# Attention on one core: front work of the next group ahead of the probabilities' transposes on TensorE, its copies ahead of the probabilities' copy on ScalarE

## The diff under test

On TensorE the values, both halves of the keys and the transposes of the raw rows come ahead of the transposes of the probabilities in their slot instead of behind them, and the quadratic form comes behind the probabilities' transposes instead of ahead of them, so that it now follows the first half of the keys and waits until that half has been read from bank 0. The second half of the keys, not the first, now waits until VectorE has used the quadratic form. On ScalarE the copies of all these units come ahead of the copy of the probabilities. VectorE multiplies and sums the quadratic form later: the multiplication after the row maxima of s = 2, the sum in s = 3.

```diff
--- before.py
+++ after.py
@@ -509,9 +509,9 @@
                                         t["ident32"][:, :])
                 last.then_inc(front_done, 1)
 
-            def quadratic(G, q4):
-
-                pe.wait_ge(front_read, before(G - 2, RAW) + 1)
+            def quadratic(G, q4, behind):
+
+                pe.wait_ge(front_read, before(G - 2, behind) + 1)
                 for s in range(GS):
                     last = pe.matmul(ps_f[:, 0, s * ED:(s + 1) * ED], eT[:, q4, s * P:(s + 1) * P], a["c"][:, :],
                                      start=True, stop=True)
@@ -529,7 +529,7 @@
             def keys(G, par, k):
 
                 wait(pe, front_read, before(G - 1, k))
-                if k == K0 and is_seq((G + 1) * GS):
+                if k == K2 and is_seq((G + 1) * GS):
                     pe.wait_ge(z_times_e, G + 2)
                 for u in range(2):
                     r = slice(u * ED, (u + 1) * ED)
@@ -551,13 +551,14 @@
 
                 nxt, raw = is_seq((g + 1) * GS), is_seq((g + 2) * GS)
                 if s == 0 and is_seq(g * GS):
-                    return [None, lambda: values(g, par), None]
+                    return [lambda: values(g, par), None, None]
                 if s == 1 and nxt:
                     return [lambda: turn_normal(g + 1), (lambda: turn_raw(g + 2, par)) if raw else None, None]
                 if s == 2 and nxt:
-                    return [(lambda: quadratic(g + 2, (q4 + 2) % 4)) if raw else None, lambda: keys(g + 1, 1 - par, K0), None]
+                    return [lambda: keys(g + 1, 1 - par, K0), None,
+                            (lambda: quadratic(g + 2, (q4 + 2) % 4, K0)) if raw else None]
                 if s == 3 and nxt:
-                    return [None, lambda: keys(g + 1, 1 - par, K2), None]
+                    return [lambda: keys(g + 1, 1 - par, K2), None, None]
                 return [None] * 3
 
             def slot(g, s, q4):
@@ -584,6 +585,8 @@
                     mix(s % 2, par if s > 1 else 1 - par, (s - 2) % GS).then_inc(mixed, 1)
                 if front[0]:
                     front[0]()
+                if front[1]:
+                    front[1]()
                 if is_seq(n - 1):
                     b = (s + 1) % 2
                     pe.wait_ge(exped, n)
@@ -591,8 +594,8 @@
                     for q in range(H):
                         last = pe.transpose(ps_p[:, q // HP, q % HP * P:(q % HP + 1) * P], lg[:, b, q, :], t["ident32"][:, :])
                     last.then_inc(p_turned, 1)
-                if front[1]:
-                    front[1]()
+                if front[2]:
+                    front[2]()
                 if is_seq(n - 2):
                     wait(pe, h2_done, n - 2)
                     e_cols = slice((s - 2) % GS * P, ((s - 2) % GS + 1) * P)
@@ -603,8 +606,6 @@
                         last = pe.matmul(ps_y[:, 0:DM], oT[:, s % 2, k * P:(k + 1) * P], a["wo"][:, k, :],
                                          start=False, stop=k == DT - 1)
                     last.then_inc(projected, 1)
-                if front[2]:
-                    front[2]()
 
             def mix(b, vpar, vs):
 
@@ -638,13 +639,13 @@
             def front0():
                 turn_raw(0, 0)
                 turn_weights(0)
-                quadratic(0, 0)
+                quadratic(0, 0, RAW)
                 turn_weights(1)
                 turn_weights(2)
                 turn_normal(0)
                 turn_raw(1, 1)
-                quadratic(1, 1)
                 keys(0, 0, K0)
+                quadratic(1, 1, K0)
                 keys(0, 0, K2)
                 for n in range(3, 9):
                     turn_weights(n)
@@ -685,13 +686,13 @@
 
                 nxt, raw = is_seq((g + 1) * GS), is_seq((g + 2) * GS)
                 if s == 0 and is_seq(g * GS):
-                    return [None, lambda: copy_values(g, par, V0), lambda: copy_values(g, par, V1)]
+                    return [lambda: copy_values(g, par, V0), lambda: copy_values(g, par, V1)]
                 if s == 1 and nxt:
                     return [lambda: copy_normal(g + 1, 1 - par)] + ([lambda: copy_raw(g + 2, (q4 + 2) % 4)] if raw else [])
                 if s == 2 and nxt:
-                    return [None, lambda: copy_keys(g + 1, 1 - par, K0), lambda: copy_keys(g + 1, 1 - par, K1)]
+                    return [lambda: copy_keys(g + 1, 1 - par, K0), lambda: copy_keys(g + 1, 1 - par, K1)]
                 if s == 3 and nxt:
-                    return [None, lambda: copy_keys(g + 1, 1 - par, K2), lambda: copy_keys(g + 1, 1 - par, K3)]
+                    return [lambda: copy_keys(g + 1, 1 - par, K2), lambda: copy_keys(g + 1, 1 - par, K3)]
                 return []
 
             def slot(g, s, q4):
@@ -709,14 +710,12 @@
                     act.wait_ge(mixed, n - 1)
                     wait(act, o_normed, n - 2)
                     act.copy(inv_T[:, :], ps_o[:, DT * P:2 * DT * P]).then_inc(inv_copied, 1)
-                if front and front[0]:
-                    front[0]()
+                for unit_read in front:
+                    unit_read()
                 if is_seq(n - 1):
                     act.wait_ge(p_turned, n)
                     wait(act, mixed, n - 2)
                     act.copy(pT[:, b, :, :].rearrange("p (u q) j -> p u (q j)", u=2), ps_p[:, :, :]).then_inc(p_copied, 1)
-                for unit_read in front[1:]:
-                    unit_read()
 
             def front0():
                 copy_raw(0, 0)
@@ -837,8 +836,6 @@
                                       a["bias"][:, :, :, :].rearrange("p u q j -> p u (q j)"), ALU.add).then_inc(biased, 1)
                 if is_seq(n - 3):
                     dve.bn_stats(bn2[:, m, :], h2[:, n - 3, :]).then_inc(stats2, 1)
-                if s == 2 and is_seq(n + 2 * GS):
-                    multiply_z(g + 2, par)
                 if is_seq(n - 2):
                     dve.wait_ge(inv_copied, n - 1)
                     wait(dve, projected, n - 3)
@@ -849,6 +846,8 @@
                 if s == 0 and is_seq(n + GS):
                     normalise(g + 1, 1 - par)
                 if s == 2 and is_seq(n + 2 * GS):
+                    multiply_z(g + 2, par)
+                if s == 3 and is_seq(n + 2 * GS):
                     sum_variance(g + 2)
 
                 if is_seq(n - 3):
```

## What the kernel has to compute

```python
def _L0_attn_ref(x, mask, W_qk, W_v, W_out, b_out, conv):   # x: layernorm(h), 64 x 128 x 256
    qk = x @ W_qk
    q, k = jnp.split(qk, 2, axis=-1)
    v = x @ W_v
...
    dots = jnp.einsum('bhid,bhjd->bhij', q, k) * SCALE       # 8 heads, 64 wide
...
    attn = jax.nn.softmax(dots + bias[None], axis=-1)
    out = jnp.einsum('bhij,bhjd->bhid', attn, v)             # 8 heads, 32 wide
    out = out.transpose(0, 2, 1, 3).reshape(b, n, h * dv)
    return out @ W_out + b_out
h = h + _L0_attn_ref(_layernorm(h, axis=-1), ...)
h = h + _L0_ffn_ref(_layernorm(h, axis=-1), ...)
```

## The kernel as it stood

| | |
|---|---|
| median of 3 runs | 1030.02 us (1027.47 to 1032.55) |
| the profiled execution: time, span | 1029.48 us, 1027.3 us |
| mean granted TensorE clock over the span | 0.974 of full speed |
| busy over the span: PE, ACT, DVE | 90%, 68%, 78% |
| busy in the 60 us from 200 to 260 us: PE, ACT, DVE | 54.77, 49.75, 46.51 us |

### Profiler output for the unedited kernel

How to read it: one execution, slowest core, us unless ns; L and a number is a source line. 1 busy time by engine, 2 the same in 40 slices (tenths; PEclk the granted TensorE clock), 3 DMA queues, 4 the chain that set the end, 5 groups by cost and what they waited for, 6 DMA issues and landing times.

```text
span 1027.3 us, 17910 instructions
## 1 busy us (share of the span) xinstructions
PE 924.0 (90%) x5800; PEld 535.5 (52%) x5800; DVE 799.8 (78%) x1116; ACT 695.0 (68%) x1534; POOL 159.9 (16%) x203
## 2 busy tenths in 40 slices
PE   5779999999899999983999999999979999499998
PEld 4445555555555555551444444444424444288887
DVE  3656777777677777774677769999979999978885
ACT  2368888888788888880333338888869999624332
POOL 4322222222222221000000003333310000000000
PEclk9999999999899999996999999999989999699999
DMA  7000000000000000001576687888845656747762
GB/s 237 6 6 27 27 27 27 26 27 27 26 26 26 26 27 22 21 22 41 179 248 236 226 281 260 288 281 287 278 149 196 200 196 210 266 164 240 241 219 78
DMA packets 62132, 138.60 MB, mean 135 GB/s; under 512 B 22208, under 2 KB 33792, under 8 KB 61952
## 3 DMA queue, kind: packets, MB, share of 16 engines
q1 hardware_dynamic: 59600, 135.64, 38.3%
q0 software_dynamic: 2048, 2.10, 1.1%
q10 hardware_dynamic: 432, 0.22, 0.1%
HBM read 65.59 MB, written 68.16 MB: 130 GB/s over the span
## 4 chain that ended last, share of the span: by engine, by line
PE 31%; DMA 6%; ACT 6%; issue 4%; DVE 3%; POOL 2%; SPq 1%; DVEq 0%; ACTq 0%; POOLq 0%
PE ps_c L1536 18%; PE ps_c L1182 12%; DMA work<-gate_scratch 6%; POOL work L1276 2%; ACT work L1238 2%; ACT work L1235 2%; ACT wgate_hl L1241 1%; DVE big L1314 1%; SPq L1095 1%; ACT big L1208 0%; DVE xq_hl L1383 0%; ACT work L1214 0%; DMA work<-work 0%; ACT wgate_hl L1219 0%; DVE wgate_hl L1356 0%
## 5 line engine op out<-in xcount | busy, mean ns | idle before, releaser
L1536 PE MATMUL ps_c<-xq_hl,wup_hl 128*128 (+1 forms) x1152 | 255.7, 382 | 8.8 <-DVE amax L1309 4.4
L705 ACT ACTIVATE lg<-lg,row_max 128x128 f32<-128x128 f32 x512 | 198.3, 395 | 1.7 <-issue 1.7
L1536 PEld LDWEIGHTS ps_c<-xq_hl,wup_hl 128*128 128x128 f16 x1152 | 111.8, 98 | 151.8 <-DVE amax L1309 10.3
L1182 PE MATMUL ps_c<-wdown_hl,work 128*128 128x256 f16 x1152 | 128.3, 275 | 7.5 <-DVE work L1390 7.5
L1536 PE MATMUL ps_c<-xq_hl,wgate_hl 128*128 (+1 forms) x576 | 126.8, 384 | 7.0 <-DVE xq_hl L1294 7.0
L1182 PEld LDWEIGHTS ps_c<-wdown_hl,work 128*128 128x128 f16 x1152 | 113.8, 99 | 22.0 <-issue 7.8
L1204 ACT COPY big<-ps_c 128x1536 f32<-128x1536 f32 x32 | 46.0, 1438 | 100.1 <-PE ps_c L1536 100.1
L836 DVE TENSOR_TENSOR lg<-ps_scores,pos_bias 128x1024 f32<-128x1024 f32 x64 | 78.4, 1225 | 42.5 <-PE ps_scores L574 39.6
L717 ACT COPY pT<-ps_probs 128x1024 f32<-128x1024 f32 x64 | 64.8, 1012 | 59.5 <-PE ps_probs L592 59.5
L592 PE MATMUL ps_probs<-ident,lg 128*128 128x128 f32 x512 | 71.6, 284 | 34.9 <-ACT lg L705 34.9
L1248 ACT CAST work<-xq_hl 128x1536 f16<-128x1536 int16 x32 | 47.1, 1472 | 82.7 <-DVE xq_hl L1383 82.7
(11 more groups left out here) (180 smaller groups left out, 1384.2 us busy)
## 6 DMA issues: line engine op xcount, KB each, us to landing
gate_scratch<-big SPq DMA_DIRECT2D x32, 768.0 KB, 3.4
work<-gate_scratch SPq DMA_DIRECT2D x32, 768.0 KB, 4.3
level_scratch<-work SPq DMA_DIRECT2D x32, 384.0 KB, 2.4
work<-level_scratch SPq DMA_DIRECT2D x32, 384.0 KB, 3.4
qu_scratch<-work SPq DMA_DIRECT2D x32, 384.0 KB, 2.5
xq_hl<-qu_scratch SPq DMA_DIRECT2D x16, 768.0 KB, 5.6
h_scratch<-big SPq DMA_DIRECT2D x16, 512.0 KB, 2.6
xq_hl<-h_scratch SPq DMA_DIRECT2D x16, 512.0 KB, 6.3
```

The costliest lines, as they stand in the source:

```text
L705: last = act.activation(lg[:, b, q, :], lg[:, b, q, :], ACT.Exp, bias=row_max[:, b, q:q + 1], accum_out=sums[:, b, q:q + 1])
L1182: last = pe.matmul(ps_c[b % 2][:, s // 2, s % 2 * DM:(s % 2 + 1) * DM], o_hl[:, b % 2, xh, k * GT + s * P:k * GT + (s + 1) * P], t["wdown" ...
L1536: last = pe.matmul(ps[:, f, :], w[:, wh, k, cols], xq[:, xh, k, tok], start=i == 0, stop=i == len(terms) - 1)
```

## On the chip

Run time went down by 2.6%.

The changed kernel took 1002.66 us (1000.65 to 1004.83, 4 runs) against 1029.73 us (4 runs): a ratio of 0.9736, 95% interval 0.9704 to 0.9769, 27 us less. The profiled execution spans 998.5 us instead of 1027.3 us. The feed-forward layer's first instruction (`x_tok`) starts at 448.5 us instead of 476.4 us, so 27.9 us of the 28.8 us are won in or before the attention.

A forecast was written before the change was run, and what follows sets the result against it. TensorE and ScalarE were taken to wait for each other in turn in the attention. A 31 us ceiling less 6 to 8 us of new small waits left 23 us over 16 groups: 1007 us predicted, range 999 to 1020 us.

The forecast's parts named there:

- ceiling: Attention, TensorE's waits for exponentials: 0.50 us a slot over 62 slots, 31 us, the most the change could gain.
- new small waits: Attention slots: ScalarE's work and VectorE's row maxima come close behind TensorE's; 0.1 us a slot, 6 to 8 us off the gain.
- The slot s = 2: Third slot of a group: TensorE has no such wait for exponentials there, only the order changes, no gain expected.
- The slower way: Attention: front's copies end after the transposes, probabilities 0.4 us later in three slots a group, near 1047 us; slower: chance 0.05.
- The clock: TensorE, now resting less: a longer stretch at a lower granted clock would eat only part of the gain; no size given.

## Afterwards

### Why the prediction was right

**The main cause.** Before the change TensorE transposed the probabilities as soon as their exponentials were done, having waited for them in three slots of four, and ScalarE then waited for the transposes. The front's matmuls and copies stood behind those waits in both engines' order. Ahead of them they fill the waits: in the 240 us from 130 to 370 us TensorE's idle time for exponentials fell from 18.5 to 1.4 us, and a group of four slots from 25.34 to 23.64 us, 1.70 us. That is 27 us over 16 groups, and the kernel went from 1029.73 to 1002.66 us. The match is closer than it should be, since two smaller terms nearly cancel, 2.8 us more won in one irregular group and 1.9 us lost in the prologue (both below). With both engines' orders changed except at s = 2, the third slot of a group, and in the prologue the kernel took 1000.67 us; with TensorE's alone 1020.11 us; with ScalarE's alone 1056.75 us. So neither order brings the gain by itself: -9 and +27 us apart, -29 us together.

**The sum.** The prediction gave 23 us for the gain: a ceiling of 31 us, TensorE's waits for exponentials over 62 slots, less 6 to 8 us for new small waits of 0.1 us a slot. The mechanism was right and the gain 4 us larger: the deduction is the term that was mis-sized. By its own rate it was 6 us, and the sum took 8 us. In a regular group TensorE waited 0.75 + 0.74 + 0.31 = 1.80 us before and won 1.70 us, so the new small waits are 0.1 us a group and not 0.4 us. The ceiling was some 3 us too high for regular groups (1.80 us over 15.5 groups is 28 us), because the 18.5 us hold one wait of 2.58 us. Two terms were left out:

- Before, TensorE's granted clock fell to 0.50 after this wait and the group took 29.53 us; after, the same place had a wait of 1.36 us, the clock stayed at 1.00 and the group took 25.07 us. That is 4.46 - 1.70 = 2.8 us more than a regular group won. It is what one execution of each kernel shows.
- The prologue lost 1.9 us, since the quadratic form behind the first keys delays VectorE's weight levels: the first scores start at 56.89 us, with the old prologue at 55.05 us.

Between first scores and the start of the feed-forward layer the slots won 29.8 us, less the 1.9 us of the prologue 27.9 us. So the gain was larger than forecast because more was hidden; that the two terms left out nearly cancel is luck.

**The slot s = 2.** "Only the order changes there, and I expect no gain" held: with this slot and the prologue put back the kernel took 1000.67 us against 1002.66 us, of which the old prologue explains 1.8 us, and a regular group lasted 23.59 us against 23.64 us, although ScalarE waited 1.4 us in this slot again. TensorE then has both halves of the keys between two sets of transposes, and the exponentials are done before it gets there.

**New small waits from ScalarE and VectorE.** ScalarE's work was said to be almost as long as TensorE's. It is: ScalarE's exponentials shortened by 0.43 us a slot gave 25 us before the change and only 4 us after it, but TensorE's work shortened by 0.62 us a slot gave 24 us after it, 0.37 us a slot, because then the exponentials were waited for again (11.9 us in 240 us). The changed kernel is bound by TensorE with ScalarE some 0.4 us a slot behind. VectorE's row maxima cost nothing that these runs show. The price of the shortened exponentials can be checked: the Trainium skill, ScalarE: Activation LUTs, in its rules for kernel authors, budgets about 0.3 us an activation and 0.83 ns an element; by 391 and 337 ns for 128 and 64 columns, in the changed kernel and in the one with shorter exponentials, the traces have 0.84 ns an element and 0.28 us besides, so they agree.

**The slower way.** The strongest way to a slower kernel was that the front's copies end after the transposes and nothing is hidden, with 1047 us (its own terms, 0.4 us in three slots of 16 groups, add up to 1049 us). That did not happen, since the matmuls moved too: the values' copies ran from 200.92 to 201.99 us and the transposes from 200.82 to 201.91 us. With ScalarE's order changed alone it did, at 1056.75 us: ScalarE stood 1.98 us for keys that TensorE did behind the transposes. **The clock** did not eat into the gain but, in the profiled pair, added to it: 1.00 in the 240 us after, 0.99 before, the difference being the fall in the one irregular group.

### What to carry to other kernels

Where two engines hand work to each other within one slot (exponentials, transposes, copy), draw the cycle of each: what stands between an engine's last hand-over and its next. Independent work belongs into the wait, on the producing and on the consuming engine alike; moved on one side only it gave a third of the gain or cost as much as the whole gain. The total of the bottleneck's waits is the ceiling of what an order can bring, and where an engine is busy for 99% of a stretch only less work on it helps, until the next engine's 0.4 us are used up.

### What the runs showed of the hardware that was not expected

- ScalarE's first copy of a front unit started only when TensorE's whole group of matmuls for both banks had ended (keys at 213.88 us for 1.13 us, copy at 215.04 us), though each bank's matmul signals for itself. The ends of matmuls are modelled in the trace, so it can't be said from it when the first bank was really full.
- The granted clock in the profile and TensorE's pace did not always go together. From 50 to 60 us the clock was 0.51 in the changed kernel and 1.00 in the one with shorter exponentials, and TensorE's groups there started and lasted the same: 1.09 us at 54.39 and 54.40 us, 2.08 us at 56.89 and 56.90 us. The scores' group that took 2.08 us there took 1.13 us in the regular groups of all kernels. Whether the low clock cost nothing there or both kernels ran at the slower pace whatever was recorded, the traces don't tell.
- Elsewhere they did go together: with 0.50 from 263 to 266 us in the kernel before, eight transposes took 1.97 us instead of 1.09 us. This fall came behind a wait of 2.58 us. In the kernel with ScalarE's order changed alone a wait of 2.57 us stood in the same place, ahead of 275.43 us, and there the clock stayed at 1.00 and the transposes took 1.09 us. A wait of this length may or may not be followed by a fall.
